# Rolled loops on the compute engines, and a later place for the gate scaling, in a two-layer equivariant graph network

### Which function is being tuned?

```python
h = relu(layernorm(x));  x = x + L0(h, edge_attr_16, edge_attr_4, src, dst)
h = relu(layernorm(x));  x = x + L1(h, node_vec1, edge_attr_3, edge_attr_64, src, dst)

# L0, per edge (L1 is alike, with a two-layer radial network and a feed-forward part behind it)
msg = (s_n @ Ws_src)[src] + (s_n @ Ws_dst)[dst]          # and the same for vectors
w1 = rbf @ W_rbf
m1 = tensor_product(msg, y0, y1, w1)                      # scalar, dot and cross products
a = sum(leaky_relu(m1_s @ W_alpha) * alpha_dot)           # per head
alpha = segment_softmax(a, dst)
val_v = (m1_v @ Wv_val) * sigmoid(val_s @ Wg);  val_s = sigmoid(m1_s @ Ws_val)
m2 = tensor_product(val_s, val_v, y0, y1)
agg = segment_sum(alpha * linear(m2), dst)
out = node + agg @ Wp
```

### What does the change do?

In `nodes`, `edges`, `scatter` and `feed` the middle groups become the body of a loop on the engine (`Fori`), with the first and last groups still written out. The loop bodies hold 4 groups in `nodes`, 1 in `edges`, 2 in `scatter` and 6 in `feed`; they run 5, 47 (each layer), 22 (each layer) and 7 times. Inside a loop, semaphore targets and slices that depend on the group are computed from the loop's register. GpSimd's own loops over the gathers in `edges` and over the stores in `scatter` stay written out. Apart from the loops, ScalarE's program in layer 0 of `edges` issues `scaled_gates` behind `after` in every case. The arithmetic is the same.

```diff
@@ nodes @@
+        LOOPS = (S - 5) // XB
+        FULL = 3 + XB * LOOPS
         def steps(run, step):
-            for k in range(-1, S + 1):
+            for k in range(-1, 3):
+                step(k, k, 0)
+            with run.Fori(0, LOOPS) as i:
+                for b in range(XB):
+                    step(i * XB + (3 + b), 3 + b, i)
+            for k in range(FULL, S + 1):
                 step(k, k, 0)
...
                 def step(k, at, i):
-                    t = Tick(dve, vec, 0, 0, before + sum(ticks(n) for n in range(-1, k)))
+                    if isinstance(k, int):
+                        t = Tick(dve, vec, 0, 0, before + sum(ticks(n) for n in range(-1, k)))
+                    else:
+                        t = Tick(dve, vec, k - 3, CHAIN + 3 * NG, before + sum(ticks(n) for n in range(-1, 3)))
@@ edges @@
         def run_steps(run, body):
             first = lambda g: kinds_at(g)[0] if kinds_at(g) else None
-            for g in range(STEPS + DEPTH - 1):
-                body(groups(g, 0), units_before(g), kinds_at(g), g < STEPS - 1, first(g + 1))
+            for g in range(LOOPED.start):
+                body(groups(g, 0), units_before(g), kinds_at(g), True, first(g + 1))
+            with run.Fori(0, len(LOOPED)) as i:
+                body(groups(i, LOOPED.start), i * U + units_before(LOOPED.start), KINDS, True, KINDS[0])
+            for g in range(LOOPED.stop, STEPS + DEPTH - 1):
+                body(groups(g, 0), units_before(g), kinds_at(g), False, first(g + 1))
...
+                        after(at[kind], j, kind, at)
                         if layer == 0 and "B" in kinds and kind == kinds[-1]:
-                            if kind == "B":
-                                after(at[kind], j, kind, at)
-                                scaled_gates(at["B"], j)
-                            else:
-                                scaled_gates(at["B"], j)
-                                after(at[kind], j, kind, at)
-                        else:
-                            after(at[kind], j, kind, at)
+                            scaled_gates(at["B"], j)
@@ scatter @@
+        LOOPS = (STEPS - 5) // 2
         def steps(run, step):
-            for k in range(-1, END):
+            for k in range(-1, 3):
+                step(k, k, 0)
+            with run.Fori(0, LOOPS) as i:
+                step(i * 2 + 3, 3, i)
+                step(i * 2 + 4, 4, i)
+            for k in range(3 + 2 * LOOPS, END):
                 step(k, k, 0)
@@ feed @@
+        FIRST = 4
+        LOOPS = (S - 2 - FIRST) // YB
+        FULL = FIRST + YB * LOOPS
         def steps(run, step):
-            for k in range(-1, S + 4):
+            for k in range(-1, FIRST):
+                step(k, k, 0)
+            with run.Fori(0, LOOPS) as i:
+                for b in range(YB):
+                    step(i * YB + (FIRST + b), FIRST + b, i)
+            for k in range(FULL, S + 4):
                 step(k, k, 0)
```

More of the change, by code:

```diff
@@ L1637, in step @@
                 def step(k, at, i):
-                    t = Tick(dve, vec, 0, 0, sum(ticks(n) for n in range(-1, k)))
+                    if isinstance(k, int):
+                        t = Tick(dve, vec, 0, 0, sum(ticks(n) for n in range(-1, k)))
+                    else:
+                        t = Tick(dve, vec, k - 3, ticks(k), sum(ticks(n) for n in range(-1, 3)))
                     pieces = add_up(t, k + 1) if inside(k, -1, STEPS - 1) else iter(())
@@ L1808, in step @@
                 def step(k, at, i):
-                    t = Tick(dve, vec, 0, 0, before + sum(ticks(n) for n in range(-1, k)))
+                    if isinstance(k, int):
+                        t = Tick(dve, vec, 0, 0, before + sum(ticks(n) for n in range(-1, k)))
+                    else:
+                        t = Tick(dve, vec, k - FIRST, chain.TICKS + 2 + 2 * R, before + sum(ticks(n) for n in range(-1, FIRST)))
                     ends = outputs(2 * k - 7, k - 4, (at - 4) % YB, 1) if unit(2 * k - 7) else iter(())
```

### Where does the old version spend its time?

How to read it: one execution, slowest core, us unless ns; L and a number is a source line. 1 busy time by engine, 2 the same in 40 slices (tenths; PEclk the granted TensorE clock), 3 DMA queues, 4 the chain that set the end, 5 groups by cost and what they waited for, 6 DMA issues and landing times. The chain is left out here.

```text
span 3412.9 us, 68184 instructions
## 1 busy us (share of the span) xinstructions
PE 2482.9 (73%) x16926; PEld 2194.4 (64%) x16926; DVE 2959.0 (87%) x15269; ACT 2195.5 (64%) x6676; POOL 1541.0 (45%) x1308
## 2 busy tenths in 40 slices
PE   1000699999997788846777777776377569999998
PEld 0000699999996677746666666665366547777776
DVE  7999799999999878868988888888877678898885
ACT  3888577777775444425656666665243378888885
POOL 1444555555552688864544444442376601111111
PEclk9999999999998899978989998998688879999999
DMA  4887333333331355531111111111254366666663
GB/s 173 323 323 296 135 95 96 93 93 93 96 96 42 55 71 71 70 54 46 49 46 48 48 48 47 47 48 27 90 162 160 117 180 157 146 158 153 153 143 52
DMA packets 156675, 375.45 MB, mean 110 GB/s; under 512 B 42299, under 2 KB 85339, under 8 KB 145553
## 3 DMA queue, kind: packets, MB, share of 16 engines
q1 hardware_dynamic: 66640, 249.49, 21.0%
q0 software_dynamic: 89664, 121.73, 19.5%
HBM read 210.91 MB, written 167.15 MB: 111 GB/s over the span
## 5 line engine op out<-in xcount | busy, mean ns | idle before, releaser
L929 PE MATMUL e_tp<-weights_all,e_normed 128*128 128x128 f32 x1176 | 210.5, 292 | 496.6 <-DMA e_normed<-table_g,dst 345.2
L982 ACT COPY e_turned<-e_tp 128x384 f32<-128x384 f32 x980 | 469.0, 479 | 71.7 <-PE e_tp L929 46.7
L929 PEld LDWEIGHTS e_tp<-weights_all,e_normed 128*128 128x128 f32 x1176 | 154.1, 154 | 525.0 <-issue 513.9
L902 POOL DMA_INDIRECT e_rows<-out,src x196 | 206.8, 1055 | 365.5 <-ACT e_u L1019 310.5
L1500 POOL DMA_INDIRECT out<-a_rows,row x196 | 310.0, 1582 | 131.6 <-ACT a_rows L1576 96.0
L1746 POOL DMA_DIRECT2D out<-f_o x98 | 83.5, 852 | 597.4 <-DVE f_o L1801 588.6
L1576 ACT COPY a_rows<-a_out 128x160 f32<-128x160 f32 x394 | 115.8, 294 | 348.9 <-DMA out<-a_rows,row 171.3
L902 POOL DMA_INDIRECT e_normed<-table_g,src x196 | 200.6, 1023 | 240.2 <-PE e_tp L929 217.3
L1532 PE MATMUL a_out<-weights_l,a_turned 128*128 128x160 f32 x788 | 207.7, 348 | 139.2 <-ACT a_turned L1571 138.6
L1503 POOL DMA_INDIRECT table_agg<-a_rows,row x196 | 198.2, 1011 | 177.8 <-ACT a_rows L1576 135.9
L941 PE MATMUL e_mm<-weights_l,e_turned 128*128 128x160 f32 x784 | 191.1, 327 | 114.7 <-ACT e_turned L982 113.7
(11 more groups left out here) (314 smaller groups left out, 9897.7 us busy)
## 6 DMA issues: line engine op xcount, KB each, us to landing
n_x<-in_x SPq DMA_DIRECT2D x28, 1120.0 KB, 7.3
out<-n_x SPq DMA_DIRECT2D x28, 1120.0 KB, 4.1
table_g<-n_g SPq DMA_DIRECT2D x28, 1120.0 KB, 4.9
table_agg<-e_fill SPq DMA_DIRECT2D x49, 640.0 KB, 3.6
q_x<-out SPq DMA_DIRECT2D x49, 640.0 KB
f_x<-out SPq DMA_DIRECT2D x49, 640.0 KB, 3.9
f_agg<-table_agg SPq DMA_DIRECT2D x49, 640.0 KB, 5.4
out<-f_o POOLq DMA_DIRECT2D x98, 320.0 KB
```

The source lines that it names most:

```text
L902: nc.gpsimd.indirect_dma_start(to, None, table, bass.IndirectOffsetOnAxis(ap=at, axis=0), bounds_check=bound).then_inc(gathered[j], 16)
L929: last = nc.tensor.transpose(tp[:, slot, c * P:(c + 1) * P], src[:, c * P:(c + 1) * P], w["ident"])
L982: nc.scalar.copy(turned[:, KINDS.index(kind), j % RING], tp[:, slot, 0:3 * P]).then_inc(tp_moved, 1)
```

### What were the times without the change?

| | |
|---|---|
| median of 3 runs | 3414.94 us (3405.8 to 3421.71) |
| the profiled execution's own time | 3414.94 us |
| its span | 3412.9 us, 68184 instructions |
| PE busy | 2482.9 us (73%) |
| VectorE (DVE) busy | 2959.0 us (87%) |
| ScalarE (ACT) busy | 2195.5 us (64%) |
| GpSimd (POOL) busy | 1541.0 us (45%) |
| mean granted TensorE clock | 0.934 |

### What was predicted before the run?

The prediction took nearly dense instruction streams as the bound where the change acts, VectorE busy 1329.87 of 1510 us. It summed 3415 + 75 (swap) + 180 (loops) = 3670 us and said 3665, range 3480 to 3900.

### Faster or slower?

Slower: a run takes 3.8% more time than it did.

The changed kernel takes 3542.93 us (3533.22 to 3549.02, 4 runs) beside 3410.96 us for the kernel before in the same comparison: 1.038 times as long, 95% interval 1.0342 to 1.0418. The profiled execution took 3532.82 us, its span is 3531.2 us.

A forecast was written before the change was run, and what follows sets the result against it.

The forecast's parts named there:

- Both terms: The forecast's two additions to 3415 us: 75 us for layer 0's later gate scalings, 180 us for the engines' loop passes.
- The swap: Layer 0's edge loop: gate scalings behind message copies delay the next turned copy, 0.4 us x 188 looped tiles = 75 us.
- The loops: Compute engines' loops in all stages: 150 passes, each charged 1.2 us, VectorE's mean wait for gathered rows, 180 us.
- Register work: Inside the loops: semaphore values and addresses worked out in registers come on top or hide behind operations; no size given.
- The way to the other side: Loop bodies stay near the engine, 0.26 us idle absorbs the moved scalings; about 3395 us, faster by 20; faster 0.06.

### Why was the prediction right on the whole, and its sizes were not?

The forecast was 3665 us (3480 to 3900), slower; measured were 3542.93 us, slower by 132. The direction and the mechanism of the swapped scalings were right; of the loops, it was right that a branch back can cost a fetch, and wrong that every pass does. Both terms were too large.

**The loss has two causes of nearly equal size, and they add: the later place of the scalings, and stalls of VectorE at the branches back of its long loop bodies.** Moving two ScalarE scalings behind the message copies cost 58 us when it alone was done in the written-out kernel (3472.18 us) and 60.7 us of 792.0 in layer 0's edge stage when it alone was undone. The loops without that move cost 68 us (3482.25 us).

**The swap was forecast at 75 us (0.4 us for each of 188 looped tiles) and measured 58 to 61, 0.32 us a tile.** The reasoning held: ScalarE had filled a wait for TensorE with this work (0.66 us of scaling, 0.26 us of idle time left). Behind the copies, the work pushes back the next turned copy, by 0.47 us in the tile looked at (the two scalings overlap in part), so TensorE and then VectorE wait. TensorE was busy for 710 of this stage's 723 us; with the swap alone its weight loads waited 57.5 us for the turned copy, 192 times, beside 1.5 us in 4 waits before. That VectorE waits for the scaled gates, the other way in which they could cost time, is in no trace. ScalarE's idle time before the message copy grew to 0.72 us while its total busy time did not rise: 64% of the span before, 61% after.

**The loops were forecast at 180 us, 150 passes x 1.2 us, and measured 68. This is the step that failed.** The step charged every pass with one fetch. A pass has no uniform price. In the stages with short VectorE bodies (139 and 168 recorded instructions in the edge stages) a pass was almost free: 47 passes of layer 0's edge stage cost 8.5 us, 0.18 each. Where the body was long (400 in nodes, 539 in feed), VectorE stood 5.4 us at a branch back in nodes and about 3 in feed, and these 10 taken branches with the steps around them made 24.7 + 30.6 = 55 us of the 68. Writing out VectorE alone in those two stages, while all other engines went on looping, brought nodes back from 355.8 to 331.1 us and feed from 709.0 to 684.6, the kernel from 3542.93 to 3489.53. Two errors of opposite sign met in the term: its price of 1.2 us, borrowed from a wait for gathered rows, was too low for a branch that stalls, and its count of 150 was far too high. That the forecast came as near as it did is in part luck.

**That a stall is a fetch of code is shown by where the transfers stand and by changing the length of the body alone.** The instruction transfers come in bursts around the stall. Making VectorE's bodies in the edge stages 502 and 324 instructions long brought 2.3 to 2.9 us of standing still at the branches back, one entry for each of the 22 in layer 1, and 295 instruction transfers instead of 118, although there were fewer branches. With the short body, some 730 us of layer 0's edge stage (435 to 1163 us) hold four instruction transfers; with 502 instructions 675 us of it hold 69. With a body of 260 no branch back stalled. The Trainium skill, Runtime: NRT & Kernel Launch, Instruction fetch mechanics, says that a taken branch whose target lies outside the window of two pages stalls for a fetch; the traces agree. The same section of the Trainium skill gives a page as 256 instructions, so that two would hold 512, an estimate from that figure. Bodies of 260 recorded instructions ran without a stall here and bodies of 324 with one at every branch back; for this kernel the measurement decides.

**Register work was named as an addition that might hide, and it mostly hid.** VectorE ran 3102 register instructions in layer 0's edge stage that the written-out kernel does not have; with the 47 passes they cost at most the 8.5 us. About that much stands in VectorE's waits for ScalarE's message copy, 0.2 us about once a pass, and not in its own register work. In feed about 0.25 us a step, some 10 us, is left over beside the stalls, an estimate from step times of 13.15 and 12.9 us.

**The way to the other side, that short bodies run free and idle time absorbs the swap, did not come.** The idle time did not absorb it: it moved and grew, from 0.26 to 0.72 us a tile. Instruction traffic fell from 4.24 to 1.28 MB and no wait fell with it that the stage times show, except perhaps in layer 1's scatter stage, which was 7 to 10 us shorter in all traces with loops (295.7 to 298.5 us beside 305.1 and 306.0). Layer 1's edge stage was longer at the same time (869.8 to 874.1 beside 855.1 and 863.0, where its body was not changed). Why is open.

### What carries over to other kernels?

Price a loop by the length of each engine's body and by its taken branches, not by its passes: short bodies cost almost nothing here even on an engine that is 87% busy, long ones cost one or two stalls on each way back, and in two stages it was enough to write out the one engine, VectorE, that stood at them. Look in the waits for "issue" entries whose count equals the number of branches back, and for instruction transfers beside them. The count alone proves nothing: in layer 1's edge stage of the changed kernel TensorE's weight loads have 92 such entries, two for each of 46 branches, while from 1680 to 2459 us there are four instruction transfers in all. And when an engine's operation fills the wait for another engine, its place in the order has a price though its duration stays the same: here 0.66 us of work moved behind two copies cost 0.32 us on each tile.

### What did the runs show of the hardware?

- A branch back in a body of 324 or more recorded instructions: one or two stalls of 1.5 to 3.9 us on VectorE, the first 3 to 13 records behind the branch, the second at 17 to 23. In nodes they were 2.9 and 2.4 us at each of four branches.
- 3102 added register instructions on VectorE over 188 looped tiles cost at most 8.5 us, in a stage where it is busy for 689 of 723 us.
- A stall of 2.3 to 2.9 us cost 1.0 us in layer 0's edge stage, where TensorE is busier than VectorE, and 1.55 us in layer 1's, where part of it replaced a wait for gathered rows. In nodes, where VectorE sets the pace, the stalls cost nearly all of their length (21.8 of the 24.5 us lost).
